# Copies of transposed rows move from VectorE to ScalarE in a two-layer conditioned kernel

### What is the reference?

```python
# layer 0, every bitlinear quantises its rows to -128..127 and its weights to -1, 0, 1
mx = _layernorm(x) * (1 + sc_msa[:, None, :]) + s_msa[:, None, :]
i = _bitlinear(mx, wi, ni)
f = jax.nn.sigmoid(_bitlinear(mx, wf, nf))
i = jax.nn.silu(i) * (1 - f)
o = _hgrn_scan(i, f)
g = _bitlinear(mx, wg, ng)
o = _rmsnorm(o, gn, 1e-05) * jax.nn.silu(g)
attn_out = _bitlinear(o, wo, no_)
x = x + g_msa[:, None, :] * attn_out
mlp_in = _layernorm(x) * (1 + sc_mlp[:, None, :]) + s_mlp[:, None, :]
x = x + g_mlp[:, None, :] * _hgrn_mlp(mlp_in, wm1, nm1, wm2, nm2)
# layer 1
xm = _modulate(_ln(x), sh_msa, sc_msa)
q, k, v = xm @ Wq + bq, xm @ Wk + bk, xm @ Wv + bv   # 16 heads of 16
w = jax.nn.softmax(jnp.einsum('bqhc,bkhc->bhqk', q / DH, k), axis=-1)
x = x + g_msa[:, None, :] * (jnp.einsum('bhqk,bkhc->bqhc', w, v).reshape(B, S, H) @ Wo + bo)
xm2 = _modulate(_ln(x), sh_mlp, sc_mlp)
x = x + g_mlp[:, None, :] * (jax.nn.gelu(xm2 @ W1 + b1, approximate=False) @ W2 + b2)
```

### What does the change do?

Nine copies per batch of layer 0 (`take_qT` five times, `take_hT` four times), both `modulated` of each batch of layer 1, and the copy of `kT1` are taken out of VectorE's program and put into ScalarE's, as activations Copy or Identity with a scale and a bias per partition. `kT0` and the queries `qT1` stay on VectorE. The strings of digits of all four stages and all engines are new, as the programs have other numbers of steps; those of LAST are shown.

```diff
@@ -574,7 +574,7 @@
 
 
 
-DVE_L0, DVE_L1, POOL_L0, POOL_L1 = 96, 30, 18, 6
+DVE_L0, DVE_L1, POOL_L0, POOL_L1 = 96, 28, 18, 6
 
 U_OF = (0, 1, 0, 1, 0)
 NORM_OF = ("ni", "nf", "ng", "no_", "nm1")
@@ -611,36 +611,36 @@
...
 LAST = {
-    "tensor": "1011011011001100011011110010100001010011100010001010101010101010011010101010101010011000100010001100"
-              "010001010010110101101101000111111101101100000101101010010010110101111111",
-    "vector": "001110101111010011110101010001000001010000001000101111001111110011",
-    "scalar": "11011000111100100101010001010101010101010101010101000010100100010101111011110000001100111111",
-    "pool": "00011101100011",
+    "tensor": "0101010011000011101000110101001101100101000111001110011001010001010101001010101000110111000100111001"
+              "010100101010011010101101110100101111110000010011011010100011001010111111",
+    "vector": "001101010011000010010101111101010100100001110101000111110011",
+    "scalar": "01100001110010101010101010101010101010100101001010101010101010100101010101111011000100110011001111",
+    "pool": "00011110100011",
 }
 
 
@@ -1033,9 +1033,9 @@
                 for t in range(T):
                     v.tensor_scalar(u[:, t, :], u[:, t, :], qs[:, t:t + 1], ROUND32, ALU.mult, ALU.add).then_inc(round_set, 1)
 
-            def take_qT(v, job, n, b):
-                l0.wait_filled(v, job, b)
-                v.tensor_copy(qT[:, n, :, :].rearrange("p c l -> p (c l)"), half_int(job)).then_inc(l0.freed(job), 1)
+            def take_qT(act, job, n, b):
+                l0.wait_filled(act, job, b)
+                act.activation(qT[:, n, :, :].rearrange("p c l -> p (c l)"), half_int(job), ACT.Copy).then_inc(l0.freed(job), 1)
 
             def layer0_vector(v, b):
                 seq = Steps(v, dve0, b * DVE_L0)
@@ -1050,14 +1050,8 @@
                 yield
                 yield from quantise(v, seq, 1, 0, b)
                 yield
-                take_qT(v, "qT0", 0, b)
-                yield
                 yield from quantise(v, seq, 2, 0, b)
-                yield
-                take_qT(v, "qT1", 1, b)
-
-                yield
-                take_qT(v, "qT2", 2, b)
+
                 yield
                 v.wait_ge(dq_set, 5 * b + 3)
                 seq.did(v.tensor_scalar(dqw[:, 0, :], dq[:, 2, :], WM["wg"], None, ALU.mult))
@@ -1118,8 +1112,6 @@
                 l0.wait_read(v, "oT1", b)
                 yield from quantise(v, seq, 3, 1, b)
                 yield
-                take_qT(v, "qTo", 0, b)
-                yield
                 v.wait_ge(dq_set, 5 * b + 4)
                 seq.did(v.tensor_scalar(dqw[:, 1, :], dq[:, 3, :], WM["wo"], None, ALU.mult))
 
@@ -1151,8 +1143,6 @@
                 v.wait_ge(mx_set, 2 * T * b + 2 * T)
                 yield from quantise(v, seq, 4, 2, b)
                 yield
-                take_qT(v, "qTm", 1, b)
-                yield
                 v.wait_ge(dq_set, 5 * b + 5)
                 seq.did(v.tensor_scalar(dqw[:, 2, :], dq[:, 4, :], WM["wm1"], None, ALU.mult))
                 yield
@@ -1166,9 +1156,6 @@
                 for t in range(T):
                     yield
                     yield from hidden_vector(v, t, b)
-                    if t >= 2:
-                        yield
-                        take_hT(v, t - 2, b)
                     if t >= 1:
                         yield
                         yield from quantise_hidden(v, seq, t - 1, b)
@@ -1177,13 +1164,9 @@
                         gated(v, seq, t - 2, b)
 
                 yield
-                take_hT(v, T - 2, b)
-                yield
                 yield from quantise_hidden(v, seq, T - 1, b)
                 yield
                 gated(v, seq, T - 2, b)
-                yield
-                take_hT(v, T - 1, b)
                 yield
                 gated(v, seq, T - 1, b)
                 assert seq.count == DVE_L0, seq.count
@@ -1217,10 +1200,11 @@
                 v.tensor_scalar(uh, uh, col[4], ROUND32, ALU.mult, ALU.add).then_inc(roundh_set, 1)
                 seq.did(v.tensor_scalar(col[10], col[2], WM["wm2"], None, ALU.mult))
 
-            def take_hT(v, t, b):
+            def take_hT(act, t, b):
                 job = f"hT{t}"
-                l0.wait_filled(v, job, b)
-                v.tensor_copy(qT[:, 2 * (t % 2), :, :].rearrange("p c l -> p (c l)"), half_int(job)).then_inc(l0.freed(job), 1)
+                l0.wait_filled(act, job, b)
+                act.activation(qT[:, 2 * (t % 2), :, :].rearrange("p c l -> p (c l)"), half_int(job), ACT.Copy)\
+                    .then_inc(l0.freed(job), 1)
 
             def gated(v, seq, t, b):
 
@@ -1238,6 +1222,9 @@
                     act.wait_ge(mx_set, 2 * T * b + t + 1)
                     mean_square(act, t, mx[:, t, :], D, ss[:, t:t + 1]).then_inc(ss_set, 1)
 
+                for n in range(3):
+                    yield
+                    take_qT(act, f"qT{n}", n, b)
                 for n, name in enumerate(("wi", "wf")):
                     job = f"dq{n}"
                     yield
@@ -1281,6 +1268,8 @@
                     else:
                         act.wait_ge(o_set, 2 * b + t // 2 + 1)
                     mean_square(act, t, mx[:, t, :], D, ss[:, t:t + 1]).then_inc(ss_set, 1)
+                yield
+                take_qT(act, "qTo", 0, b)
 
                 yield
                 act.wait_ge(ss_set, 3 * T * b + 2 * T)
@@ -1289,11 +1278,16 @@
                         yield
                     act.wait_ge(mx_set, 2 * T * b + T + t + 1)
                     mean_square(act, t, mx[:, t, :], D, ss[:, t:t + 1]).then_inc(ss_set, 1)
+                yield
+                take_qT(act, "qTm", 1, b)
 
                 yield
                 act.wait_ge(dqm_set, b + 1)
                 yield from tanh_gates(act, 0, b)
                 for t in range(T):
+                    if t >= 2:
+                        yield
+                        take_hT(act, t - 2, b)
                     yield
                     for s in "ab":
                         l0.wait_read(act, f"u{t}{s}", b)
@@ -1306,6 +1300,9 @@
                     if t < T - 1:
                         yield
                         yield from tanh_gates(act, t + 1, b)
+                for t in range(T - 2, T):
+                    yield
+                    take_hT(act, t, b)
 
             def tanh_gates(act, t, b):
                 hid = Z[:, t % 2, :, :].rearrange("p c l -> p (c l)")
@@ -1639,17 +1636,14 @@
                     else:
                         seq.did(xh_t)
 
-            def modulated(v, seq, job, scale, shift, b, batch):
-
-                l1.wait_filled(v, job, b)
+            def modulated(act, job, scale, shift, b, batch):
+
+                l1.wait_filled(act, job, b)
                 c6col = c6cols[:, batch % 2, :, :]
                 for c in range(DC):
-                    xT_c = v.tensor_scalar(xT[:, c, :], pair(job)[:, c, :], c6col[:, scale, c:c + 1], c6col[:, shift, c:c + 1],
-                                           ALU.mult, ALU.add)
-                    if c == DC - 1:
-                        xT_c.then_inc(l1.freed(job), 1)
-                    else:
-                        seq.did(xT_c)
+                    last = act.activation(xT[:, c, :], pair(job)[:, c, :], ACT.Identity, scale=c6col[:, scale, c:c + 1],
+                                          bias=c6col[:, shift, c:c + 1])
+                last.then_inc(l1.freed(job), 1)
 
             def take_qkv(v, seq, t, b):
                 job = f"qkv{t}"
@@ -1697,9 +1691,6 @@
                     v.wait_ge(c6_stored, 16)
                 unit(v, seq, x2, 0, b)
 
-                yield
-                v.wait_ge(mod1_in[batch % 2], 128 * (batch // 2) + 128)
-                modulated(v, seq, "xT", SC_MSA, S_MSA, b, batch)
                 for t in range(T):
                     yield
                     take_qkv(v, seq, t, b)
@@ -1717,13 +1708,8 @@
                 v.tensor_reduce(bound[:, :], values_bank[0:1, 0:P], AX.X, ALU.max).then_inc(lo.freed("bound"), 1)
                 yield
                 lo.wait_read(v, "bound", b)
-                for i in range(2):
-                    job = f"kT{i}"
-                    if i:
-                        yield
-                    l1.wait_filled(v, job, b)
-                    v.tensor_copy(Kst[:, 4 * i:4 * i + 4, :].rearrange("p a l -> p (a l)"), flat_pair(job).bitcast(F16))\
-                        .then_inc(l1.freed(job), 1)
+                l1.wait_filled(v, "kT0", b)
+                v.tensor_copy(Kst[:, 0:4, :].rearrange("p a l -> p (a l)"), flat_pair("kT0").bitcast(F16)).then_inc(l1.freed("kT0"), 1)
                 yield
                 take_queries(v, "qT1", 1, b)
                 largest_bits = v.value_load(bound[:, :].bitcast(I32))
@@ -1758,8 +1744,6 @@
                 v.wait_ge(mv1_set, 2 * b + 2)
                 unit(v, seq, x3, 1, b)
                 yield
-                modulated(v, seq, "x2T", SC_MLP, S_MLP, b, batch)
```

(50 more changed lines are left out.)

### What did one profiled run look like?

One profiled execution on the slowest core, in us unless ns is written; L12 is line 12 of the kernel. 1 busy time (PEld: TensorE's weight loads), 2 busy tenths in 40 slices (PEclk: granted clock), 3 DMA queues, 4 the chain that ended last, 5 costly groups with the idle time before them and its releaser, 6 DMA issues.

```text
span 739.0 us, 8176 instructions
## 1 busy us (share of the span) xinstructions
PE 477.3 (65%) x2757; PEld 265.0 (36%) x2770; DVE 479.7 (65%) x1119; ACT 324.9 (44%) x496; POOL 193.2 (26%) x230
## 2 busy tenths in 40 slices
PE   1222016335465568784996688869939678889996
PEld 1222015111124343223573432244725411146575
DVE  2788899988889786687578866893756600044202
ACT  2985324242331147862412387723005489932310
POOL 1020450234364720215237102260362000001100
PEclk9999999667787698997997889979969889998999
DMA  9990700040002100000004000000010000000001
GB/s 345 415 321 9 237 1 0 1 155 16 1 0 32 71 1 1 1 2 1 0 1 114 1 1 1 1 1 0 0 44 0 2 1 2 0 1 1 0 1 57
DMA packets 23952, 34.01 MB, mean 46 GB/s; under 512 B 8546, under 2 KB 20443, under 8 KB 23651
## 3 DMA queue, kind: packets, MB, share of 16 engines
q1 hardware_dynamic: 23864, 33.43, 13.6%
q10 hardware_dynamic: 42, 0.01, 0.0%
HBM read 31.29 MB, written 2.15 MB: 45 GB/s over the span
## 4 chain that ended last, share of the span: by engine, by line
PE 37%; DVE 26%; ACT 12%; issue 6%; POOL 6%; DMA 1%; SPq 1%; PEldq 0%; DVEq 0%; POOLq 0%; ACTq 0%
PE banks L1628 8%; ACT b_arena L1813 7%; PE banks L1616 6%; PE banks L1471 5%; ACT a_arena L1813 3%; PE banks L1450 2%; PE banks L1550 2%; PE banks L1460 2%; PE banks L974 2%; PE banks L1538 2%; PE banks L1597 1%; PE banks L863 1%; PE banks L882 1%; DVE a_arena L1034 1%; POOL a_arena L1346 1%
## 5 line engine op out<-in xcount | busy, mean ns | idle before, releaser
L1813 ACT ACTIVATE b_arena<-banks 128x1024 f32<-128x1024 f32 x96 | 97.0, 1085 | 10.0 <-PE banks L1538 9.8
L839 ACT ACTIVATE junk<-a_arena 128x256 bf16<-128x256 f32 (+1 forms) x48 | 27.2, 570 | 88.0 <-DVE a_arena L1012 69.1
L863 PE MATMUL banks<-ident_bf,a_arena 128*128 128x128 bf16 x120 | 17.0, 281 | 62.1 <-DVE a_arena L1034 62.1
L1538 PE MATMUL banks<-b_arena 64*128 64x512 f16 x192 | 39.3, 415 | 22.7 <-ACT b_arena L1813 14.5
L1550 PE MATMUL banks<-b_arena 128*32 128x512 f32 x384 | 51.9, 618 | 1.7 <-ACT b_arena L1813 1.4
L1628 PE MATMUL banks<-W,b_arena 128*128 128x256 f32 x192 | 44.0, 380 | 0.1
L1616 PE MATMUL banks<-b_arena,W 128*128 128x512 f32 x96 | 43.5, 601 | 0.0
L1739 DVE COPY b_arena<-banks 128x512 f32<-128x512 f32 x12 | 8.3, 689 | 51.5 <-PE banks L1550 51.5
L1387 POOL TENSOR_TENSOR a_arena<-a_arena 128x1024 f32<-128x1024 f32 x12 | 29.1, 2428 | 45.9 <-DVE a_arena L1206 38.4
L1813 ACT ACTIVATE a_arena<-banks 128x1024 f32<-128x1024 f32 x32 | 36.2, 1130 | 8.8 <-PE banks L1538 8.8
L1827 ACT ACTIVATE b_arena<-banks,b 128x512 f32<-128x512 f32 x24 | 15.3, 683 | 54.6 <-PE banks L1616 54.6
(11 more groups left out here) (363 smaller groups left out, 1246.8 us busy)
## 6 DMA issues: line engine op xcount, KB each, us to landing
big<-in_L_cond_wa SPq DMA_DIRECT2D x6, 1536.0 KB, 20.2
a_arena<-params_scratch SPq DMA_DIRECT2D x3, 768.0 KB, 4.9
W<-in_L_cond_wm SPq DMA_DIRECT2D x1, 2048.0 KB, 15.3
W<-in_L_cond_W SPq DMA_DIRECT2D x2, 1024.0 KB, 7.7
a_arena<-in_L_cond_wa SPq DMA_DIRECT2D x1, 1792.0 KB, 8.9
a_arena<-in_L_cond_wa SPq DMA_DIRECT2D x1, 1536.0 KB, 14.4
a_arena<-in_x SPq DMA_DIRECT2D x3, 512.0 KB, 4.2
b_arena<-in_L_cond_Wc SPq DMA_DIRECT2D x1, 1536.0 KB
```

What stands on the lines that cost most here:

```text
L839: return act.activation(junk[:, t * D:t * D + src.shape[-1]], src, ACT.Square, scale=width ** -0.5, accum_out=to)
L863: last = pe.transpose(dst[:, c, t * P:(t + 1) * P], low_halves(U[:, U_OF[n], t, c * P:(c + 1) * P]), ident_bf)
L1538: last = pe.matmul(pair(job)[:, e, :], Kst[rows, GH // 2 * g + p, k * P:(k + 1) * P], Qst[rows, GH // 2 * g + p, :], start=True, stop=True)
L1813: act.activation(Pr[:, n % 2, j, :, :], pair(job), ACT.Exp).then_inc(l1.freed(job), 1)
```

### What were the times without the change?

| | |
|---|---|
| time before, median of 3 runs (lowest, highest) | 742.3 us (739.89, 742.91) |
| the profiled execution's own time | 740.77 us |
| its span in the profile | 739.0 us |
| granted TensorE clock, mean over the span | 0.883 |

### What was predicted before the run?

VectorE was taken to bound the first stage, VectorE and TensorE to share the middle, TensorE to pace the end. Gains of 5, 4 and 0 us made 9: 742.3 - 9 = 733 us, 8 times in 10 between 719 and 746.

### Faster or slower?

The edit saved 0.9% of the run time.

The changed kernel takes 734.4 us, the median of 4 runs (732.64 to 736.40), against 742.1 us before (739.89 to 742.91, 4 runs). The ratio is 0.991 with a 95% interval of 0.989 to 0.993: faster by 7.7 us. The profiled execution took 736.40 us, with a span of 734.5 us.

What follows compares the result with a forecast made beforehand.

Steps and rivals of the forecast that it cites:

- The gain in the first stage: Layer 0 of two batches: 18 copies (12.4 us) leave VectorE, the bound engine; 5 us of gain taken.
- the loss that I subtracted: First stage: half the 18 copies some 0.4 us longer in the chain of waits, plus ScalarE's added waits; 12.4 becomes 5.
- The gain in the two mixed stages: Middle stages: VectorE loses another 22 us of work, but copies now stand behind attention's exponentials; 4 us of gain taken.
- The last stage, put at 0: Last stage: TensorE paces and VectorE has time to spare, so 0 us of gain.
- The way to the other side: Mixed stages: 18 copies waiting behind or holding up exponentials delay TensorE, 20 us back, about 753 us; slower by over 0.5%: 0.19.
- The relief of 42 us: Whole kernel: 36 copies, 16 half modulations and four K copies leave VectorE, 25 + 13 + 5 = 42 us less.
- as predicted (57): Whole kernel: the moved work adds 38 + 8 + 11 = 57 us on ScalarE, idle for half the span.

### Why was the prediction right in the sum and off in its terms?

The prediction said 733 us; the kernel takes 734.4. That the sum came out is luck. By one profile of each kernel it put the first stage's gain 7.2 us too low, and the outcome of the two mixed stages 9.2 us and that of the last stage 2.5 us too favourable; these errors cancel in large part.

**The main cause.** The kernel is faster because the first stage, layer 0 of two batches at once, is bound by VectorE and went from 164.2 to 152.0 us: VectorE's busy time in it fell from 147.2 to 138.8 us and its idle time from 17.0 to 13.2. With the first stage alone changed the kernel took 730.0 us, with all but the first stage changed 745.4, against 742.1 before. It takes both halves of the change: with the work moved but the old orders of steps kept, the first stage took 163.7 us (138.8 busy, 24.9 idle), with the new orders but the work back on VectorE 161.3 us (149.9 busy, 11.4 idle), and these kernels took 744.95 and 747.1 us, both slower than before. That holds for these orders; other places for the moved steps in the old orders were not tried.

**What bounds the kernel.** The prediction had VectorE set the pace of the first stage and ScalarE have room. That was right; the run with the work put back shows it, where 11.1 us more of VectorE's time made that stage 9.3 us longer.

**The gain in the first stage, put at 5 us: mis-sized, 12.2 us were measured.** I took half of the 18 copies to stand in the chain of waits, each 0.4 us longer on ScalarE, and more waits in ScalarE's program. Each copy did become longer (1.02 against 0.68 us), but the way through it became shorter. From the end of a bank's last transpose to the end of its copy took 40.1 us in sum over the 18 copies before and 26.6 after, worked out from the two traces. On VectorE the filled banks stood for 27.9 us of this behind other steps before their copies began, on ScalarE for 8.2. So the loss that I subtracted was not there. This alone is not the gain either, for with the work moved in the old orders the sum is 30.9 us and the stage as long as before; with the work put back in the new orders it is 46.9. While one batch waits for its copy VectorE can work for the other, if the order lets it, and the new orders took away 3.8 us of idle time besides. I had not given the orders a term at all, neither for this nor for the loss without them.

**The gain in the two mixed stages, put at 4 us: the step that failed.** They took 292.7 us before and 297.9 after. Moving layer 0's copies there was worth nothing: with that added to the first stage's change the ratio to before stayed at 0.983. With all of the 22 us moved and the old orders kept, the two stages took 148.2 and 148.3 us against 145.7 and 147.0 before; with the new orders and nothing moved, 151.7 and 145.8. So relief of VectorE gained nothing in them, and in the second each half of the change alone cost time. VectorE was busy for 107.5 and 106.7 us in them before and TensorE for 110.6 and 114.2, so neither fills them. Which waits set their pace was not traced.

**The last stage, put at 0: missed, 203.1 to 205.6 us.** I argued that TensorE paces it and VectorE has time to spare. That is a reason why nothing is gained by relieving VectorE, not why nothing is lost by loading ScalarE. With old orders in the later stages, moving layer 1's work alone made the last stage 3.3 us longer and the kernel about 4 us slower: the moved K copy ends later, the transposes and the Q copy wait for it, and the exponentials start later. In the changed kernel the loss is another one. The last of the stage's exponentials ends 122.7 us after its start, earlier than before (124.1), but what follows takes 83.0 us instead of 79.0. With the new orders and the work put back the two parts take 123.1 and 84.0 us, with the work moved in the old orders 127.6 and 78.7. So the new orders make up for the late start of attention and lose more behind it. In that stage one more VectorE instruction is held by GpSimd, for 2.0 us, in each kernel with its new orders and in none with the old; whether that is part of the loss, and what else is, is not shown. Measured in whole kernels, the later stages of the change cost 4.4 us (734.4 against 730.0).

**The way to the other side, copies behind exponentials for 20 us: did not come.** The 18 copies of layer 0 in the mixed stages cost nothing measurable. What did cost was a copy at the start of attention, not one of layer 0 beside it.

**The relief of 42 us** (its three terms, 24.8, 13.0 and 4.8, make 43). The moved work did not all come off VectorE's busy time, which fell by 27.3 us only. In sum the durations of VectorE's instructions fell by 32.2 us, and instructions held by GpSimd, shown below, took 10.5 us more, which together are the 42.7 us moved; this had not been in the sum. The other 5 us are overlap of an instruction with the next, which busy time counts once. On ScalarE the moved work took 56.7 us, as predicted (57); its busy time rose by 52.1 us only, as its other instructions over 1024 columns, exponentials for the most part, became 7.4 us shorter in sum.

### What carries over to other kernels?

Here relief of the bound engine was only a gain when its order of work was changed with it. In a kernel with fixed orders on each engine, look at idle time beside busy time, because time taken off an engine can reappear as waits for the work that went elsewhere. The price of moving a copy is not its longer duration alone: look at how long its source stands ready before it is taken. Move work by stage, not everywhere: moving the copies gained 12 us in the stage bound by VectorE and nothing in the balanced ones, and moving layer 1's work cost 3 us where the receiving engine stands at the head of a chain. And judge new orders by stage as well: those of the last stage gained up to the end of attention and lost more behind it. The best kernel of this study is the change in the first stage alone, 730.0 us, with or without layer 0's copies in the mixed stages.

### What did the runs show of the hardware?

VectorE is held by GpSimd. In the changed kernel some VectorE instructions take many times their usual time. Of the 12 that exceed it most, 11 end within 0.15 us of the end of a multiply or add of GpSimd over 1024 columns. The longest, a scan that took 3.25 us from 129.90, began while such a multiply ran until 132.07 and ended 1.1 us behind it; its usual time is 1.21 us. In order of time, all engines, of the changed kernel (lines of the other engines left out):

```profile
359.63 1.21 DVE L1195 TENSOR_REDUCE hsa<-a_arena 128x1 f32<-128x1024 f32 x1
...
359.85 2.35 POOL L1384 TENSOR_TENSOR a_arena<-a_arena 128x1024 f32<-128x1024 f32 x1 [3.35 <-ACT a_arena L1206]
...
360.88 1.34 DVE L775 TENSOR_TENSOR hsa<-hsa 128x1 f32<-128x1 f32 x1
362.17 0.18 POOL L1388 TENSOR_TENSOR hsa<-hsa,smalla 128x1 f32<-128x1 f32 x1
...
362.25 0.16 DVE L779 TENSOR_TENSOR hsa<-hsa,smalla 128x1 f32<-128x1 f32 x1
```

A product of one column (L775), 0.16 us when alone, takes 1.34 us and ends at 362.22, just after GpSimd's multiply at 362.20. The reduction before it, with one input, takes its usual 1.21 us beside the same multiply, and so do the eight reductions of 1024 columns in this kernel that start while such a multiply already runs (1.21 to 1.22 us). The spread by line, changed kernel (shortest, median, longest in ns):

```profile
L775 DVE TENSOR_TENSOR hsa<-hsa x12: 148/967/1666, 182.5 to 513.1; 128x1 f32<-128x1 f32 x12
```

```profile
L1085 DVE TENSOR_TENSOR_SCAN b_arena<-b_arena x2: 1192/2221/3250, 129.9 to 133.1; 128x512 f32<-128x512 f32 x2
```

```profile
L1633 DVE TENSOR_SCALAR a_arena<-a_arena,mv1d,rstd1d x4: 400/400/2369, 675.8 to 678.7; 128x256 f32<-128x256 f32 x4
```

Before the change the first of these had a median of 160 ns. Summed over all VectorE instructions that ran over 150 ns longer than the median of their operation and form, the excess is 10.7 us before, 13.5 with the first stage alone changed and 21.2 in the changed kernel. It is 19.9 us with the work moved in the old orders and 20.9 with the new orders and the work put back, so it is not the relief as such: either half of the change alone brings more of VectorE's steps on SBUF to a time when GpSimd is at work. In the changed kernel about 10 of the 42 us moved come back in this way. The Trainium skill, page "SBUF — State Buffer", section on the two separate sides of SBUF, says that the two engines share a pair of ports that is locked for a whole instruction, against VectorE operations with two SBUF inputs or in a mode that uses both ports. The trace agrees: the product, the scan and the scale of 256 columns from SBUF to SBUF are held, the reduction with one input is not. No run here took the overlap away, so what it costs in the kernel's time stays open.
